# Cross-attention on 8 cores: queries and the scores of tile 0 moved up, directly behind tile 0's keys

**Trace summary.** How to read it: one execution, slowest core, us unless ns; L and a number is a source line. 1 busy time by engine, 2 the same in 40 slices (tenths; PEclk the granted TensorE clock), 3 DMA queues, 4 the chain that set the end, 5 groups by cost and what they waited for, 6 DMA issues and landing times.

```text
span 101.4 us, 2266 instructions; the slowest of 8 cores (99.9 to 101.4 us)
## 1 busy us (share of the span) xinstructions
PE 95.3 (94%) x934; PEld 81.9 (81%) x934; DVE 55.3 (55%) x91; ACT 61.8 (61%) x119; POOL 16.2 (16%) x28
## 2 busy tenths in 40 slices
PE   4986999999999999999999999999999999999980
PEld 4975988887798788879978897999798889988860
DVE  0542747020785393089619927990697199368811
ACT  5433972536596686659586955914596866457510
POOL 2000231060800000200620091002004600200000
PEclk9999998889999999999999999999999999999998
DMA  2999999900000000000000000000000000000001
GB/s 67 202 243 268 325 333 313 347 29 0 0 0 0 6 0 0 0 10 0 3 0 0 6 0 0 0 0 6 0 0 0 6 0 0 0 6 0 0 0 52
DMA packets 2025, 5.64 MB, mean 56 GB/s; under 512 B 224, under 2 KB 480, under 8 KB 1888
## 3 DMA queue, kind: packets, MB, share of 16 engines
q1 hardware_dynamic: 2016, 5.51, 17.9%
HBM read 5.37 MB, written 0.13 MB: 54 GB/s over the span
## 4 chain that ended last, share of the span: by engine, by line
PE 87%; DMA 7%; SPq 1%; ACT 1%; issue 1%; DVE 0%
PE ps L503 43%; PE ps L628 15%; PE ps L598 12%; PE ps L611 9%; DMA raw<-stream 7%; PE ps L541 4%; PE ps L517 4%; SPq L267 1%; ACT c_hl L347 1%; DVE osb L489 0%; ACT ctx_hl L396 0%; PE ps L533 0%
## 5 line engine op out<-in xcount | busy, mean ns | idle before, releaser
L469 DVE TENSOR_REDUCE minus_max<-ps 128x1 f32<-128x1024 f32 x16 | 18.8, 1220 | 24.3 <-PE ps L598 24.3
L503 PE MATMUL ps<-wv_hl,c_hl 128*128 128x256 f32 (+1 forms) x144 | 25.2, 327 | 0.5 <-ACT wv_hl L357 0.5
L503 PE MATMUL ps<-c_hl,wk_hl 128*128 128x512 f32 (+1 forms) x108 | 24.5, 375 | 1.0 <-ACT c_hl L347 1.0
L503 PEld LDWEIGHTS ps<-wv_hl,c_hl 128*128 128x128 f32 x144 | 21.5, 193 | 3.3 <-issue 1.0
L331 ACT ACTIVATE probs<-ps,minus_max 128x1024 f32<-128x1024 f32 x16 | 17.9, 1118 | 9.1 <-DVE minus_max L469 9.1
L503 PEld LDWEIGHTS ps<-c_hl,wk_hl 128*128 128x128 f32 x108 | 18.3, 188 | 6.4 <-issue 3.3
L336 ACT COPY probs_T<-ps 128x512 f32<-128x512 f32 x29 | 15.0, 601 | 2.9 <-PE ps L611 2.9
L628 PE MATMUL ps<-probs_T,v 128*64 128x128 f32 x256 | 16.0, 276 | 0.0
L628 PEld LDWEIGHTS ps<-probs_T,v 128*64 128x64 f32 x256 | 14.0, 137 | 1.5 <-issue 0.7
L598 PE MATMUL ps<-k_hl,q_hl 64*128 64x512 f32 x96 | 13.3, 405 | 0.0
L421 DVE TENSOR_SCALAR probs<-probs,rec 128x1024 f32<-128x1024 f32 x16 | 12.1, 753 | 0.6
(11 more groups left out here) (43 smaller groups left out, 59.1 us busy)
## 6 DMA issues: line engine op xcount, KB each, us to landing
raw<-stream SPq DMA_DIRECT2D x3, 512.0 KB, 9.9
raw<-stream SPq DMA_DIRECT2D x3, 384.0 KB, 10.1
raw<-stream SPq DMA_DIRECT2D x4, 256.0 KB, 9.1
raw<-stream SPq DMA_DIRECT2D x1, 1024.0 KB, 13.0
raw<-stream SPq DMA_DIRECT2D x1, 385.0 KB, 7.1
raw<-stream SPq DMA_DIRECT2D x1, 128.0 KB, 3.3
out<-osb SPq DMA_DIRECT2D x1, 128.0 KB, 1.7
```

Of the source, the lines that this page charges most:

```text
L469: nc.vector.tensor_reduce(minus_max[:, h:h + 1], S[h % 2].rearrange("p b k -> p (b k)"), AX.X, ALU.max, negate=True).then_inc(max_done, 1)
L503: last = mm(dst, lhs(l, c), rhs(r, c), start=(m == 0), stop=(m == len(terms) - 1))
```

**Starting point.**

- median of 3 runs: 103.01 us (102.84 to 103.99)
- profiled execution, its own time: 103.19 us
- its span on the slowest core (core 0): 101.4 us; the cores lie from 99.9 to 101.4
- TensorE (PE) busy: 95.3 us, 94% of the span
- ScalarE, VectorE, GpSimd busy: 61.8, 55.3, 16.2 us
- chain that ended last: PE 87%, DMA 7%, all else 6%
- idle of the split products (L503) before a unit: 1.0 us for c_hl, 0.5 us for wv_hl
- mean granted clock, cores 0 to 3 / 4 to 7 (medians): 0.990 / 0.999

**Computes.**

```python
# x (2, 512, 256), ctx (2, 1024, 256), 16 heads of 64, all float32
normed = x * rsqrt(mean(x**2, axis=-1) + 1e-6) * norm_w
q, k, v = heads(normed @ wq), heads(ctx @ wk), heads(ctx @ wv)   # wq, wk, wv (256, 1024)
attn = softmax(einsum('bhqd,bhkd->bhqk', q, k), axis=-1)
out = x + merge_heads(einsum('bhqk,bhkd->bhqd', attn, v)) @ wo   # wo (1024, 256)
```

**Change tried.** The transfer of the first query weights goes ahead of the second value weights. In the plan, Q0 and the scores of tile 0 follow X directly; X itself follows K(0,2), with K(1,2) now between the two heads' exponentials of tile 0. Behind the scores stand the four wide units W of groups 0 and 1, which stood before and behind Q0. The keys of tile 2, which stood behind the scores of tile 0, go to those of tile 1, and the other value units move on by one or two tiles. The units that stand behind the scores of tile 4 gain W(2,2) and W(2,3); from tile 5 on nothing is changed. Who evacuates a value unit depends on whether it stands ahead of PV(0) (ScalarE) or behind it (VectorE).

```diff
     [("c", 2), ("c", 3)],
+    [("wq", 0)],
     [("wv", 1)],
-    [("wq", 0)],
     [("wk", 2)],
...
-                ("K", 0, 1), ("K", 1, 1), ("c", 3), *V(0, 2), ("wv", 1), ("K", 0, 2), ("K", 1, 2), ("X",), *W(0, 4, 5),
-                ("wk", 2), ("Q", 0), *W(0, 6, 7), ("wv", 2), ("wv", 3),
-                *scores(0), *K(2), *V(1, 0, 2),
-                *T(0), *scores(1), *W(2, 0, 1, 2), ("PV", 0),
-                *T(1), *scores(2, *K(3)), ("wk", 3), ("Q", 1), ("PV", 1),
-                *T(2), *scores(3, *K(4)), ("wo", 0), *W(2, 3), ("PV", 2),
-                *T(3), *scores(4, *K(5)), *V(2, 4, 6), ("PV", 3),
+                ("K", 0, 1), ("K", 1, 1), ("c", 3), *V(0, 2), ("K", 0, 2), ("X",), ("Q", 0), ("wv", 1),
+                *scores(0, ("K", 1, 2)), *W(0, 4, 5), ("wk", 2), *W(0, 6, 7),
+                *T(0), *scores(1, *K(2)), ("wv", 2), *V(1, 0), ("PV", 0),
+                *T(1), *scores(2, *K(3)), ("wk", 3), ("Q", 1), ("wv", 3), *V(1, 2), ("PV", 1),
+                *T(2), *scores(3, *K(4)), ("wo", 0), *W(2, 0, 1), ("PV", 2),
+                *T(3), *scores(4, *K(5)), *W(2, 2, 3), *V(2, 4, 6), ("PV", 3),
```

**Outcome.** The edit cost 2.9% of the run time.

The changed kernel takes 106.47 us (median; 106.26 to 108.23) against 103.43 us of the kernel before (median of four, the three executions above among them): a ratio of 1.0288, 95% interval 1.0199 to 1.0377. It is slower by about 3 us.

What follows compares the result with a forecast made beforehand. The prediction took TensorE, busy for 94% of the span, to bound the kernel. From 103.0 us, 3.0 us of new idle time less some 0.5 us regained by the clock gave 105.5 us, range 104.2 to 106.5.

Steps and rivals of the forecast that it cites:

- TensorE bounds the kernel, so any new idle time counts in full: Whole kernel: TensorE is busy 94% of the span, without a gap where the change acts (8.35 of 8.35 us).
- The queries would wait 1.65 us for the scaled rows: Between X and the queries: VectorE makes the keys' low part before scaling the rows, so TensorE idles 1.65 us.
- The scores would wait 1.35 us for both parts of the queries: Between queries and scores of tile 0: the queries' low part comes after their matmuls, so TensorE idles 1.35 us.
- No later unit would wait: Behind the scores of tile 0: the moved units still cover its softmax; no later wait was found.
- The clock would give back some 0.5 us net, up to 1.2 on core 0: TensorE's granted clock, 0.86 on core 0 for 8.35 us: gaps may keep it full; slowest core regains some 0.5 us.
- The sum: Whole kernel: 103.0 us before, plus 3.0 of new idle time, less some 0.5 from the clock, gives 105.5 us.
- The way to a time that isn't slower: Slowest cores: clock restored (1.2 us) and 0.9 us of waits removed, ending at 103.9 us; within 1% given 0.08.
- the hidden waits: In TensorE's packed rows: another 0.9 us of waits that the earlier scores would remove.

**Why the prediction was right.**

The forecast was slower, 105.5 us within 104.2 to 106.5; measured were 106.47 us against 103.43 before, only 0.03 us inside the upper bound. **The main cause is shown:** the change puts the transposition of the normalised rows (X), the queries and the scores of tile 0 next to each other on TensorE, and each needs a result of VectorE or ScalarE from the one before it. TensorE stands still for 1.79 us ahead of the queries and for 1.40 us ahead of the scores. With both gaps filled by keys that stood there anyway, and the rest of the change kept, the time is level with the kernel before (ratio 0.9984, 0.9929 to 1.0038).

- **TensorE bounds the kernel, so any new idle time counts in full.** Right. Its busy time stayed (95.3 us before, 95.2 after), and from 11.6 to 80 us it had 0.1 us of gaps on core 0 before the change (the 1.5 us for late context and value weights lie ahead of that, though behind the first keys). 1.79 + 1.40 = 3.19 us of waits met 3.0 us of loss.
- **The queries would wait 1.65 us for the scaled rows.** Measured 1.79. The transposition takes 0.38 us and the scaling 0.60; what makes the wait long is that VectorE first takes the low part of the keys, which come one unit earlier. With X put one unit earlier, ahead of these keys, the rows are scaled while the keys run, the wait is gone, and the stretch from the values ahead of these units to the wide value units behind them takes 1.70 us less on core 0.
- **The scores would wait 1.35 us for both parts of the queries.** Measured 1.40: ScalarE's copy (0.58), VectorE's subtraction (0.69), and three handovers of 0.04 to 0.05 us. With one piece of keys in this gap the kernel took 104.97 us, and the same stretch was 1.32 us shorter on core 0.
- **No later unit would wait.** Nearly right. The softmax of tile 0 is covered, but the first transposes are split by one small gap on core 0: TensorE's weight loads stop for 0.18 us at 29.05 while ScalarE empties the last wide unit's bank (28.40 to 28.99).
- **The clock would give back some 0.5 us net, up to 1.2 on core 0.** This is the step that failed; it is the term that was mis-sized. In the profile of before, cores 0 to 3 were granted 0.86 to 0.91 in the stretch around the queries and core 0 needed 8.35 us (15.92 to 24.27) for units that core 4, at full clock, did in 7.47 (16.52 to 23.99, rows below): at most 0.9 us to regain, not 1.2, and on cores 0 to 3 only. After the change the clock was full there, but the slowest core was core 4, which had nothing to regain, so none of it shows in the time. With core 4 at 101.1 us before and core 0 at 101.4, a faster core 0 could have taken 0.3 us off the slowest core at most, and not 0.5. Nor do the gaps explain the clock: with both filled, TensorE was busy for 8.32 of 8.35 us of that stretch on core 0 and the clock was 1.00 as well. Nor was the fall a habit of the kernel before: core 0's mean clock was 0.984 in that profile and 0.994 or more in 13 further executions of it. Why it fell there stays open. Core 4 before the change, from the first wide unit to the scores:

```profile
16.52 3.01 PE L503 MATMUL ps<-wv_hl,c_hl 128*128 128x512 f32 x12
...
23.99 1.65 PE L598 MATMUL ps<-k_hl,q_hl 64*128 64x512 f32 x12
```

- **The sum.** 103.0 + 3.0 - 0.5 gave 105.5. Without the clock's 0.5, from 103.43 and with the measured 3.19 us, it is 106.6, beside a measured 106.47. The loss forecast was 2.5 us, the measured one 3.0; that the time still fell inside the range is in part luck.
- **The way to a time that isn't slower** needed the clock's 1.2 us back on the slowest core and another 0.9 us of waits hidden in TensorE's rows. The slowest core had no clock to regain, no row shows the hidden waits, and the time came out 2.6 us above the 103.9 that it gave.

The end of a matmul in a profile is, by the Trainium skill (Perfetto Trace Analysis, Tensor Engine Instruction), an estimate and not an observation. Here the modelled end of the queries (18.26) and the start of the copy that waited for them (18.30) fit. The two waits hang on such ends, the stretches compared above do not: they run from start to start.

**What to carry to other kernels.**

On an engine that is busy all the time, a unit's place is also the cover for the handover of the unit before it. Before dependent steps are put next to each other, add up for each pair what the other engines do in between (here copy, subtract and three handovers: 1.4 us), and see what their queues do first. One independent unit of that length between the two was enough here; and moving the producer ahead of a unit that has to run anyway cost nothing here (with both done, the ratio to the kernel before was 0.9984).

**What the runs showed of the hardware.**

TensorE's granted clock came down in two quite different ways. In the profile of the kernel before, core 0 was granted 0.81 from 15.92 to 22.00 us and 1.00 again from 23.00 on, which makes the mean of 0.86 for the stretch up to 24.27. That is between the two levels of 1.2 and 2.4 GHz, and TensorE had no idle time in the stretch. Core 1, without a gap since 7.69 us, fell with it, cores 2 and 3 only from about 20 us on, and cores 4 to 7, just as busy, had 1.00. So this fall needed no idle time.

The other fall went to 0.50, the level of 1.2 GHz, on core 1 of the run with the start as changed and all later units as before. A row of its timeline at the start:

```profile
8.80 2.83 PE L503 MATMUL ps<-wv_hl,c_hl 128*128 128x256 f32 x12 [1.95 <-ACT wv_hl L357]
```

Behind a wait of 1.95 us for the first value weights it was granted 0.50 from 9 to 12 us, and twelve matmuls took 2.83 us; on core 0 of the same run, behind 0.67 us, the same twelve took 1.85 at 1.00. Core 1's clock from 7.69 to 15.92 us was 0.79 in the mean.

The Trainium skill (TensorE: Matmul & The Clock Gate, What's actually happening) ties the low level to idleness, and core 1 agrees with that. But a wait of this length did not bring the fall each time. In the run with one piece of keys between queries and scores, core 3 waited 2.12 us for the same weights, kept 1.00, and did the twelve matmuls in 1.85 us. The gap of 1.79 us in the changed kernel had no such result either: core 0 was granted 1.00 before and behind it.
